# A decoder layer on eight cores: another order of the projections, other slots for the scores, and no products on constants at the start

**Trace summary.** The page is one execution under the profiler, slowest core; times in us unless marked ns, Lnnn a source line. Parts: engine busy times, 40 slices in busy tenths (PEclk is TensorE's granted clock), DMA queues, the critical chain, the costliest instruction groups (busy, mean ns, idle before and its releaser), DMA issues.

```text
span 338.2 us, 4595 instructions; the slowest of 8 cores (330.0 to 338.2 us)
## 1 busy us (share of the span) xinstructions
PE 300.8 (89%) x1755; PEld 239.0 (71%) x1755; DVE 247.2 (73%) x339; ACT 185.5 (55%) x253; POOL 49.6 (15%) x27
## 2 busy tenths in 40 slices
PE   7599759997875999999999678789899999999996
PEld 7578548885654677777677455467789898988973
DVE  2885699667666576675675766999989898887811
ACT  1527765264622473573573576547677886866510
POOL 0370043140330116015115100000000000000000
PEclk9599959999597899999999799999999999999995
DMA  6993479439700302101900999983599999990001
GB/s 160 305 347 117 155 204 313 167 96 251 277 0 0 124 2 78 47 1 14 324 9 0 295 301 320 335 334 131 159 308 324 314 362 315 348 334 13 2 0 62
DMA packets 16661, 61.28 MB, mean 181 GB/s; under 512 B 1440, under 2 KB 6240, under 8 KB 12544
## 3 DMA queue, kind: packets, MB, share of 16 engines
q1 hardware_dynamic: 16640, 60.99, 55.6%
HBM read 60.46 MB, written 0.52 MB: 180 GB/s over the span
## 4 chain that ended last, share of the span: by engine, by line
PE 53%; DVE 24%; DMA 8%; issue 6%; ACT 5%; POOL 2%; SPq 1%; ACTq 0%; DVEq 0%; POOLq 0%
PE bank L496 24%; PE bank L814 11%; PE bank L536 6%; DMA base_raw<-watt 4%; DMA xtile<-x 4%; PE bank L619 3%; DVE ext_lo L1108 3%; DVE base_lo L1108 3%; PE bank L567 3%; DVE pT_lo L1214 2%; PE bank L579 2%; DVE neg_max L1209 2%; DVE k_rot L1176 2%; ACT pT_hi L909 1%; PE bank L596 1%
## 5 line engine op out<-in xcount | busy, mean ns | idle before, releaser
L1108 DVE TENSOR_TENSOR base_lo<-base_raw,w_hi 128x2048 fp32r<-128x2048 f32 (+1 forms) x23 | 52.7, 2299 | 9.2 <-ACT w_hi L845 8.7
L845 ACT ACTIVATE w_hi<-base_raw 128x2048 fp32r<-128x2048 f32 (+1 forms) x23 | 44.2, 1921 | 20.5 <-DMA base_raw<-watt 14.4
L1108 DVE TENSOR_TENSOR ext_lo<-ext_raw,w_hi 128x2048 fp32r<-128x2048 f32 (+2 forms) x21 | 47.1, 2246 | 5.7 <-ACT w_hi L845 5.5
L845 ACT ACTIVATE w_hi<-ext_raw 128x2048 fp32r<-128x2048 f32 (+2 forms) x19 | 35.7, 1878 | 6.7 <-PE bank L765 3.7
L909 ACT ACTIVATE pT_hi<-bank 128x512 f16<-128x512 f32 x32 | 19.1, 596 | 27.6 <-PE bank L579 27.5
L1214 DVE SCALAR_TENSOR_TENSOR pT_lo<-bank,pT_hi 128x512 f16<-128x512 f32 x32 | 22.1, 689 | 14.4 <-ACT pT_hi L909 14.4
L496 PE MATMUL bank<-w_hi,xT_hi 128*128 128x512 f32 x80 | 23.8, 422 | 5.7 <-DVE rope L1195 5.7
L1062 POOL TENSOR_TENSOR base_lo<-base_raw,w_hi 128x2048 fp32r<-128x2048 f32 x5 | 22.9, 4597 | 25.9 <-DVE w_hi L1284 13.9
L1209 DVE TENSOR_REDUCE neg_max<-bank 128x1 f32<-128x512 f32 x32 | 20.6, 685 | 5.9 <-PE bank L567 5.9
L903 ACT ACTIVATE prob<-bank,neg_max 128x512 f32<-128x512 f32 x32 | 21.6, 685 | 5.3 <-DVE neg_max L1209 5.1
L496 PE MATMUL bank<-w_hi,x3T_hi 128*128 128x512 f32 (+1 forms) x88 | 24.0, 394 | 0.3 <-ACT x3T_hi L1006 0.3
(11 more groups left out here) (177 smaller groups left out, 600.8 us busy)
## 6 DMA issues: line engine op xcount, KB each, us to landing
base_raw<-watt SPq DMA_DIRECT2D x12, 1024.0 KB, 9.5
ext_raw<-wgu SPq DMA_DIRECT2D x12, 1024.0 KB, 12.1
base_raw<-wgu SPq DMA_DIRECT2D x8, 1024.0 KB, 13.6
ext_raw<-wdown SPq DMA_DIRECT2D x7, 1040.0 KB, 13.7
base_raw<-wdown SPq DMA_DIRECT2D x4, 1040.0 KB, 13.0
c_raw<-ctx SPq DMA_DIRECT2D x8, 512.0 KB, 5.6
base_raw<-watt SPq DMA_DIRECT2D x8, 512.0 KB, 8.3
gb_raw<-gu_b SPq DMA_DIRECT2D x5, 384.0 KB, 8.5
```

Source lines behind the costliest of these rows:

```text
L845: nc.scalar.activation(w_hi[:, c % NW, 0:width(c)], raw(c)[:, 0:width(c)], ACT.Copy).then_inc(w_hi_made, 1)
L1108: nc.vector.tensor_tensor(low(c)[:, 0:n], raw(c)[:, 0:n], w_hi[:, c % NW, 0:n].bitcast(F32), ALU.subtract).then_inc(low_made["V"], 1)
```

**Old kernel.**

| | us |
|---|---|
| median of three runs | 340.28 |
| the profiled execution's own time | 339.99 |
| its span, slowest core | 338.2 |
| spans of the eight cores | 330.0 to 338.2 |
| TensorE busy, in matmuls | 300.8 (89%) |
| VectorE busy | 247.2 (73%) |
| ScalarE busy | 185.5 (55%) |
| GpSimd busy | 49.6 (15%) |

**Computes.**

```python
x = x + attn(layernorm(x))     # q, k, v = x Wq.T, x Wk.T, x Wv.T; 32 heads of 32; 512 tokens
                               # q, k = rope(q), rope(k); softmax(q k.T / sqrt(32)) v; then Wo.T
x = x + fake_quant(layernorm(x)) @ fake_quant(ctx)      # ctx 1024 x 1024
x = x + ffn(layernorm(x))      # silu(gate) * up, hidden width 2752, rank 16 terms, then down
```

**Change tried.** The projections are issued as V (first half), Q (first half), V (second half), Q (second half), K. The score pairs go from even to odd slots and the lags of what follows them grow by one slot (two for the turn of a finished group). The tiles of x no longer lie in weight buffers 3 and 4, so that their loads don't wait for the transposes of x. 70 products on constants ahead of these transposes are dropped. The queues of all engines are reordered to fit.

```diff
-PROJ = [(kind, h, i) for kind in "vqk" for h in range(2) for i in range(2)]
+PROJ = [(kind, h, i) for kind, h in (("v", 0), ("q", 0), ("v", 1), ("q", 1), ("k", 0), ("k", 1)) for i in range(2)]
 K0 = 8
...
 QUARTERS = 4
-SCORE_LAG, TURN_LAG, AV_LAG = 6, 8, 9
-SUM_LAG, NORM_LAG = 13, 14
-HIGH_SLOT = ((O0 + 1, 8), (O0 + 2, 16), (O0 + 3, 24), (NATT, 32), (NATT + 1, 37))
-OUT_SLOT = [17, 21, 25, 29, 33, 37, 40, 44]
+SCORE_LAG, TURN_LAG, AV_LAG = 7, 9, 10
+SUM_LAG, NORM_LAG = 14, 16
+HIGH_SLOT = ((O0 + 1, 8), (O0 + 2, 16), (O0 + 3, 24), (NATT, 34), (NATT + 1, 39))
+OUT_SLOT = [18, 22, 26, 30, 34, 38, 42, 46]
 TWO_BANKS = 26
...
 NSLOT = OUT_SLOT[-1] + 1
-WARM = (70, 20, 65)
+WARM = (0, 20, 65)
...
 UNITS = [(0, 0), (0, 1), (1, 0), (1, 1), (0, 2), (0, 3), (1, 2), (1, 3)]
-UNITS += [(c, t) for c in range(2, NCH) if not K0 <= c < O0 for t in range(KC if c < 4 else 1)]
+UNITS += [(c, t) for c in range(2, NCH) if not K0 <= c < O0 for t in range(KC if c in (4, 5) else 1)]
...
-    base_raw, base_lo, at_base = [], [], []
+    base_raw, base_lo = [], []
     for i in range(BASE_RAW):
...
         base_lo.append(mem.over(at, f"base_lo{i}", [P, SLOT], F32R))
-        at_base.append(at)
-    xtile = [mem.over(at_base[(4, 4, 3, 3)[t]] + 4 * D * (t % 2), f"xtile{t}", [P, D], F32) for t in range(KC)]
     w_hi, _ = mem.new("w_hi", [P, NW, SLOT], F32R)
...
     NPROB = 3
-    prob, _ = mem.new("prob", [P, NPROB, SEQ], F32)
+    prob, at_prob = mem.new("prob", [P, NPROB, SEQ], F32)
+    xtile = [mem.over(at_v1 + 4 * D * t if t < 3 else at_prob, f"xtile{t}", [P, D], F32) for t in range(KC)]
+    assert 4 * D * 3 <= 2 * KC * HH * 3 * HD and 4 * D <= 4 * NPROB * SEQ
     a_raw = mem.over(at_pT, "a_raw", [P, NK, R3], F32)
...
-        return g % 2 if g < NG - 3 else 1
+        return S_BANK[0] if g < NG - 3 else 1
...
                         sp.wait_ge(av_done, NH)
-                elif c in (3, 4):
-                    sp.wait_ge(x_turned, 2 * KC)
                 src = chunk_source(c)
...
             sp.dma_start(scal[:, 0:4], quant_in.partition_broadcast(P)).then_inc(quant_loaded, 16)
+            load_chunk(3)
             for i in range(NCR):
                 load_context(i)
-            load_chunk(3)
             load_chunk(4)
...
                 load_context(i)
-            load_chunk(5)
-            load_chunk(6)
+            for c in range(5, 9):
+                load_chunk(c)
             for i in range(2 * NCR, NK):
                 load_context(i)
-            for c in range(7, NATT):
+            for c in range(9, NATT):
                 load_chunk(c)
...
                         pe.wait_ge(k_lo, g - 1)
-                    wait(pe, a_lo_made, g - HG + 1)
                 hi, lo = (w.rearrange("p (k c) -> p k c", k=NK)
...
                 wait(pe, exp_done, pair[0])
+                if at_slot(pair[0], HG + 6) is not None:
+                    pe.wait_ge(a_lo_made, min((pair[0] - HG - 6) // HG + 1, NG - 3))
                 pe.wait_ge(k_lo, g + 1)
...
                     pe.wait_ge(k_lo, NG - 1)
-                    pe.wait_ge(a_lo_made, NG - 3)
                 for c in range(KC):
...
                 pe.wait_ge(o_normed, g + 1)
-                pe.wait_ge(k_lo, min(g + 3, NG))
-                wait(pe, a_lo_made, g if g > NG - 3 else 0)
+                if g < NG - 3:
+                    pe.wait_ge(exp_done, HG * (g + 2) + 1)
+                elif g == NG - 3:
+                    pe.wait_ge(k_lo, NG)
+                else:
+                    pe.wait_ge(a_lo_made, g)
                 pe.transpose(bank[a_bank(g)][:, 0:P], attn[:, g * P:(g + 1) * P], ident).then_inc(a_turned, 1)
...
                         turn_x(2 + c)
-            for c in range(2, 4):
-                if c == 3:
+            for c in range(2, K0):
+                weights_hi(c)
+                if PROJ[c][0] == "q":
+                    project(c, 0)
+                    continue
+                for t in range(KC):
+                    if c == 4:
+                        pe.wait_ge(v_rest, t + 1)
+                    project(c, t, (0, 1) if c == 4 else (0, 1, 2))
+                for t in range(KC if c == 4 else 0):
+                    project(c, t, (2,))
+                if c == 4:
+                    turn_rope(0)
                     turn_angles()
-                weights_hi(c)
-                for t in range(KC):
-                    if c == 2:
-                        pe.wait_ge(v_rest, t + 1)
-                    project(c, t, (0, 1) if c == 2 else (0, 1, 2))
-                for t in range(KC if c == 2 else 0):
-                    project(c, t, (2,))
-            for c in range(4, K0):
-                weights_hi(c)
-                project(c, 0)
-            turn_rope(0)
...
                     project_keys(i // QUARTERS, i % QUARTERS)
-                if i == 2:
+                if i == 3:
                     turn_rope(1)
-                if at_slot(i, NORM_LAG) is not None:
-                    turn_attn(at_slot(i, NORM_LAG))
                 if scored(i):
...
                     attend(i - AV_LAG)
+                if at_slot(i, NORM_LAG) is not None:
+                    turn_attn(at_slot(i, NORM_LAG))
                 if i in (NH + 6, NH + 7):
...
             split_high(3)
+            for v in range(2):
+                value_first(v)
             act.wait_ge(scal_made, 1)
...
                 context_affine(i)
-            for v in range(KC):
+            for v in range(2, KC):
                 value_first(v)
             split_high(4)
+            split_high(5)
             for i in range(NCR, 2 * NCR):
                 context_affine(i)
-            split_high(5)
             split_high(6)
+            split_high(7)
+            split_high(8)
+            rope_high(0)
+            for i in range(2):
+                act.wait_ge(angles_turned, i + 1)
+                nc.scalar.activation(rope_k[:, i, :], bank[5 + i][:, :], ACT.Copy).then_inc(rope_k_made, 1)
+            split_high(9)
             for v in range(KC, 2 * KC):
...
                 context_affine(i)
-            for i in range(2):
-                act.wait_ge(angles_turned, i + 1)
-                nc.scalar.activation(rope_k[:, i, :], bank[5 + i][:, :], ACT.Copy).then_inc(rope_k_made, 1)
-            split_high(7)
-            split_high(8)
-            split_high(9)
-            split_high(10)
-            rope_high(0)
-            split_high(11)
-            split_high(12)
+            for c in range(10, 13):
+                split_high(c)
             rope_high(1)
             for i in range(NSLOT):
-                if at_slot(i, NORM_LAG) is not None:
-                    attn_high(at_slot(i, NORM_LAG))
                 if 0 <= i - TURN_LAG < NH:
...
                     keys_high(at_slot(i, QUARTERS))
+                if at_slot(i, NORM_LAG) is not None:
+                    attn_high(at_slot(i, NORM_LAG))
                 for c, first in HIGH_SLOT:
...
                         split_quarter(c, i - first)
-                if i == NH + 8:
+                if i == NH + 9:
                     nc.scalar.activation(warm[:, 0:1], warm[:, 1:2], ACT.Sqrt)
...
                 split_low(c)
-            for v in range(2 * KC):
-                value_third(v)
             for h in range(2):
+                for v in range(KC * h, KC * (h + 1)):
+                    value_third(v)
                 rope_sum(h)
...
                 dve.wait_ge(used, project_count("q", h, 0))
-                if h == 0:
-                    dve.wait_ge(v3_made, 2 * KC)
+                dve.wait_ge(v3_made, KC * (h + 1))
                 src = bank[Q_BANK[h]][:, :].rearrange("p (h d) -> p h d", d=HD)
...
                 wait(dve, v3_made, v - 3)
+                if v == KC:
+                    dve.wait_ge(rope_turned, 1)
                 nc.vector.tensor_tensor(rest, bank[t][:, :].rearrange("p (h d) -> p h d", d=HD), vp[h][:, t, :, 0:HD],
...
                 group = at_slot(i, SUM_LAG)
-                if at_slot(i, NORM_LAG) is not None:
-                    attn_low(at_slot(i, NORM_LAG))
+                if at_slot(i, NORM_LAG + 1) is not None:
+                    attn_low(at_slot(i, NORM_LAG + 1))
                 if at_slot(i, QUARTERS) is not None:
...
                     attn_sums(group)
+                for n in scored(i):
+                    maximum(n)
                 if at_slot(i, QUARTERS + 1) is not None:
                     keys_low(at_slot(i, QUARTERS + 1))
-                for n in scored(i):
-                    maximum(n)
                 if 0 <= i - TURN_LAG < NH:
...
             nc.vector.reciprocal(R2, S2).then_inc(scal_made, 1)
-            for c in range(1, 4):
-                split_low(c)
+            split_low(2)
+            split_low(3)
+            for v in range(2):
+                value_parts(v)
             dve.wait_ge(tab_loaded, 16)
...
                 context_codes(i)
-            for v in range(KC):
+            for v in range(2, KC):
```

(23 more changed lines are left out.)

**Effect.** The changed kernel is slower: 355.73 us in the median of 12 runs, beside 345.05 us of the kernel before in 12 runs of its own. On these the median span is 343.1 us after, over 62 cores. The kernel before stands at 336.0 and 335.6 us in the profiled execution, by die, and at 336.45 us over 42 undisturbed cores of the experiments.

A forecast was written before the change was run, and what follows sets the result against it. Until the first scores TensorE was taken to bound the kernel, with holes opened by other engines. 15.5 us of waits plus about 7 us of low clock, 22.5 us, less 4 us of costs, took 340.3 to about 322 us, range 316 to 330.

The forecast's parts named there:

- all these waits go, 15.5 us: Before first scores, TensorE's waits (V's banks 5.7, Q's rotation 5.4, keys' low part 3.8, queueing 0.65 us) nearly all go.
- 7 us of low clock go with the holes: Before the first scores, products behind each hole ran at the lower clock; about 7 us goes with the holes.
- two more slots in the drain, 2 to 3 us; new waits, 1 us: Costs: TensorE waits for the softmax chain in attention's drain, 2 to 3 us; reordered queues bring new waits, 1 us.
- the products on constants are worth nothing: At the start, dropping them priced at nothing: transposes behind them ran slow anyway, sixteen in 3.65 us.
- The way to no gain that I named: Late V second-half weights, new scores colliding with key rotation, first projections at low clock; near 337 us, within 2%, chance 0.07.

**Why the prediction was wrong.**

The forecast was 322 us, 5% faster: 22.5 us of waits and low clock to go, 4 us to be paid. The kernel became 2.2% slower (ratio 1.022, interval 1.0152 to 1.0288). Two steps failed: the new waits, priced at 1 us, and the waits at the start, which did not go as a whole. Figures of one core below are of core 1, and undisturbed cores are those with a mean granted clock of 0.93 or more.

**The main cause** is a wait that the change builds into the attention loop. A finished group of heads is now turned into the bank of the even scores, and the next score pair may start only when ScalarE and VectorE have read it out. ScalarE's copy stood in its queue behind the high part of the rotated keys: in one round the turn came at 125.28 us, the copy at 128.40. This happened in five groups, 9.4 us of waits in all, and the stretch from the 5th to the 15th score pair took 74.8 us instead of 64.8. Of these 10.0 us, some 7.3 are more idle time (other waits of some 2 us went in return) and 2.7 are longer products, as the granted clock fell from 0.97 to 0.91. With only the new attention loop in the kernel before, the same 9.4 us and 74.7 us appeared, and the undisturbed cores rose from 336.45 to 346.4 us. With ScalarE's copy and VectorE's low part moved ahead in their queues, and the bank, the slot of the turn and the odd slots left alone, the waits fell to 1.2 us and the same stretch took 63.6 us. So it is the place in the queues that costs, not the bank. By the Trainium skill, page "PSUM — Partial Sum Buffer", section "Engine vs sequencer instructions", the queues of ScalarE, VectorE and GpSimd are strictly first in, first out; the trace of the changed kernel agrees for ScalarE, whose copy of 0.27 us started 3.12 us after the turn, behind that of the keys.

**Step "all these waits go, 15.5 us": failed.** The sum was 5.7 us for the banks of V, 5.4 for Q's rotation, 3.8 for the first keys' low part and 0.65 of queueing, on core 4. On core 1 the first three came to 12.9 us before, and 10.2 us of waits stood there after: 7.6 for Q's rotation and 2.6 for the banks of V, which the keys now waited for. No wait stood any more between the products of V and Q, which ended 8.0 us earlier (74.3 instead of 82.3 us), and that for the first keys' low part went. It failed for Q's rotation. Of the 8.0 us only 6.2 were left at the first score. ScalarE's first parts of V's second half stood behind a split of weights that waited for its load, and VectorE's rotation stood behind these parts, two context codes and another split:

```profile
71.92 1.92 ACT L847 ACTIVATE w_hi<-base_raw 128x2048 fp32r<-128x2048 f32 x1 [2.71 <-DMA base_raw<-watt]
...
73.75 2.04 ACT L894 ACTIVATE vp<-bank 128x512 bf16<-128x512 f32 x4
...
76.91 2.06 PE L533 MATMUL bank<-xT_hi,w_hi 128*128 128x512 f32 x8 [2.56 <-DVE rope L1199]
...
85.24 2.28 DVE L1111 TENSOR_TENSOR base_lo<-base_raw,w_hi 128x2048 fp32r<-128x2048 f32 x1
87.44 0.68 DVE L1160 TENSOR_TENSOR rope<-bank,tab_sb 128x512 f32<-128x512 f32 x1
...
90.27 1.09 PE L550 MATMUL bank<-tab_sb,rope 128*128 128x128 f32 x4 [7.61 <-POOL rope L1070]
```

(timeline of core 1 of the changed kernel). Q's second half was ready at 74.3 us; VectorE took it up at 87.44. I had looked at what TensorE would be given to do in the meantime and had not written out the queue of VectorE, which sets when Q comes back. With V's parts and the rotation moved ahead of the splits in these queues this wait went: the first scores came 7.6 us earlier (93.9 instead of 101.5 us, with the turn in the key bank in both, across two chips), but 3.5 us of it were lost again from the 1st to the 5th pair, 2.9 of them at a lower granted clock (0.88 against 1.00).

**Step "7 us of low clock go with the holes": half held.** From 15 to 75 us the granted clock went from 0.93 to 1.00. The products from the first of V to the last of Q took TensorE 58.96 us instead of 61.85, and what it did from there to the first score 13.21 us instead of 13.98, 3.7 us less in all. But the new holes in the attention loop gave 2.7 us back: its granted clock, 0.97 before and 0.91 after, was 0.91 too with only the new loop in the kernel before, and 0.98 with only the old loop in the changed one.

**Step "two more slots in the drain, 2 to 3 us; new waits, 1 us": the first was priced too high, the second far too low.** From the last pair to the end core 1 lost 0.9 us. With the group turned in the key bank, the changed kernel was still 2.0 us behind the old loop with the new order (332.65 against 330.65 us), but not in the drain: its first score came at 98.5 to 101.5 us on undisturbed cores, against 97.5 to 98.8, as it stands one slot later. The new waits, priced at 1 us, were 9.4 us in front of the scores, and 2.6 us in front of the first keys.

**Step "the products on constants are worth nothing": nothing speaks against it.** The changed kernel began the transposes of x at the same time (12.0 us, 11.9 before), and these took 3.24 us instead of 3.65. The reason given, that their length showed a clock that had already fallen, is not shown: with the old loop in the changed kernel they took 3.65 us too, with a recorded granted clock of 1.00 from 12 to 16 us (0.50 before the change). No run put the products back alone.

**The way to no gain that I named** had late weights for V's second half, a low clock in the first projections and scores colliding with the key rotation, 1.5 us in eight groups; it ended near 337 us and was given 7%, slower by over 2% was given 2%. The first two did not come: no product of V or Q waited for weights, and the granted clock was 1.00 from 15 to 75 us. Of the third the size was about right (12 us against 10) by luck, as five groups paid and a fourth of it came through the clock. The scores met the rotation only through a copy queued behind it, and with the turn in another bank the odd slots did not wait for it. The prediction does not mention the new bank of the turn. The diff showed its wait, as a new line in the score function and a copy moved behind the keys' copy on ScalarE; it had to be priced group by group, and was not.

On the undisturbed cores the steps from kernel to kernel are: the new order -5.8 us, the odd slots and lags on top of it +2.0, the turn in the score bank with its copies behind the key rotation +10.45, which lead from 336.45 to 343.1 us by construction. The halves don't simply add: the new loop cost 10 us (9.95) in the kernel before and 12.45 in the new order. The stretch from the 5th to the 15th pair is the same in both; it is from the 1st to the 5th pair that the old start with the new loop was faster, 21.2 to 21.3 us on six of eight cores against 22.9 us and more in the changed kernel, and why is not shown.

**What to carry to other kernels.**

When a buffer changes hands more tightly, write out the queue of the engine that has to free it, with the time at which each entry in front can start: a copy of 0.3 us that stood 3 us behind another entry cost its user 1.4 to 2.8 us each time round, and more through the clock. Filling a hole on the busiest engine moves its work forward only if the engine that returns the result is free then; put what others wait for ahead of preparations for later stages. And a diff that couples two gains should be taken apart: here one half gained 5.8 us by itself and the other lost 10.

**What the runs showed of the hardware.**

One of the two chips used for the experiments granted all cores a lower mean clock, 0.89 to 0.93 for the kernel before, which took 347.58 to 349.07 us there and 339.67 to 341.63 us at best elsewhere. On the changed kernel's core 7 the granted clock stood at 0.81 in ten of the eleven windows of 10 us from 20 to 130 us (0.71 in the other), between its two levels of 1.2 and 2.4 GHz (0.5 and 1.00); the same stretch of core 3 was at 1.00 up to 80 us. It held a pair of cores and not the whole die: from 20 to 80 us cores 6 and 7 were granted 0.81, cores 4 and 5 of the same die 1.00 and 0.98.

On the chip with the lower clock the time went mainly behind attention. With the two copies moved ahead, the stretch from the 5th to the 15th pair took 63.6 to 65.3 us on all its cores, and that from the 16th pair to the end 146.0 to 151.7 us, against 141.4 to 142.3 us on the undisturbed cores of the other chip with the turn in the key bank.

The wait that cost most was given by the view of waits as "issue", with no engine named; the timeline between the releasing copy (128.71 us) and the score (129.10 us) was needed to name it.
